# 29 instead of 31 coefficient tiles, three diagonal buffers, rectangle moves, low pairs' tiles first

### What does this kernel compute?

```python
def _cin_layer(x_prev, x0, W, b):
    return jnp.einsum('bik,bjk,hij->bhk', x_prev, x0, W) + b[None, :, None]
x1 = _cin_layer(inputs, inputs, W1, b1)     # inputs (512, 26, 32), W1 (128, 26, 26)
x2 = _cin_layer(x1, inputs, W2, b2)         # W2 (128, 128, 26)
res = jnp.concatenate([x1, x2], axis=1)
return jnp.sum(res, axis=-1)                # (512, 256)
```

### Which lines change?

The rows of `moments` that high tiles (126 of 128 rows used, 13 of these zeroed against single fields) and low tiles (120 of 128) left empty now take rows of inner triples: 8 pairs go to the low tiles, 13 pairs to the high tiles in place of the single fields once those have been moved away (`move_over` waits for `move_cross`), and 2 pairs to the end of the high tiles. 26 of 49 inner pairs are left, which need 3 tiles instead of 5. GpSimd has eight more small folds and more copies for the filled rows, fewer folds for the rest, and three memsets of `s` less. The inner moves are 7 rectangles instead of 17 row ranges for each chunk, the moves of single fields 3 instead of 11; for chunk 1 GpSimd issues part of the inner moves. The low tiles come first in `BATCHES` (12 batches instead of 13), and `x_diag` has three buffers instead of two. Plain changes of signatures and semaphores are left out below.

```diff
...
+def cut(pieces, row0, row1):
+    out = []
+    for row, n, p, q in pieces:
+        a, b = max(row, row0), min(row + n, row1)
+        if a < b:
+            out.append((a, b - a, p + a - row, q + a - row))
+    return out
 LOW_MOVED, HIGH_MOVED = LOW_ROWS, HIGH_ROWS
-LOW_K, HIGH_K = LOW_MOVED + AA, HIGH_MOVED + BB
-INNER = 5
+LOW_PLACE, HIGH_PLACE = LOW_MOVED + AA, HIGH_MOVED + BB
+INNER = 3
 AABB = AA + BB
+FIRST, OVER, LAST = 128 - LOW_PLACE, HALF, 128 - HIGH_PLACE
+START = FIRST + OVER
+REST = AABB - START - LAST
+A_FILL, A_OVER, A_REST = cut(A_PIECES, 0, FIRST), cut(A_PIECES, FIRST, START), cut(A_PIECES, START, AA)
+B_REST, B_FILL = cut(B_PIECES, 0, BB - LAST), cut(B_PIECES, BB - LAST, BB)
...
 SLOTS = S_INNER + INNER
-INNER_ROWS = AABB * HALF
-ROWS = [HIGH_K] * HALF + [LOW_K] * HALF + [128] * (INNER - 1) + [INNER_ROWS - 128 * (INNER - 1)]
+INNER_ROWS = REST * HALF
+ROWS = [128] * S_INNER + [128] * (INNER - 1) + [INNER_ROWS - 128 * (INNER - 1)]
...
-BATCHES = [(0, 3), (3, 6), (6, 9), (9, 11), (11, 13), (13, 16), (16, 19), (19, 22), (22, 24), (24, 26),
-           (26, 28), (28, 30), (30, 31)]
+BATCHES = [(13, 16), (16, 19), (19, 22), (22, 24), (24, 26), (0, 3), (3, 6), (6, 9), (9, 11), (11, 13),
+           (26, 28), (28, 29)]
 SLOTS_OF_PRODS = 3
-APART = 11
+DIAGS = 3
+APART = 10
 DEPTH = 3
...
             pass
-        x_diag = [sb(f"x_diag{slot}", [128, TB, GB, MC]) for slot in range(2)]
+        x_diag = [sb(f"x_diag{slot}", [128, TB, GB, MC]) for slot in range(DIAGS)]
         u_raw = sb("u_raw", [128, 6, H])
...
         high_bb = d[:, HALF:HALF + NA, high_at + 1 + AA:high_at + 1 + AABB]
-        INNER_AA, INNER_BB = S_INNER * H + NA * AABB, S_INNER * H + AA
+        INNER_AA, INNER_BB = S_INNER * H + NA - START * HALF, S_INNER * H + (AA - START) * HALF
+        OVER_AA = NA * H + ALONE - FIRST
+        FILL_AA, FILL_BB = (S_LOW + NA) * H + LOW_PLACE, HIGH_PLACE - (BB - LAST)
         def move_high(queue, c):
-            queue.dma_start(moments[c][HIGH_MOVED:HIGH_K, MC:MC + HALF, :],
+            queue.dma_start(moments[c][HIGH_MOVED:HIGH_PLACE, MC:MC + HALF, :],
                             moments[c][AA:AA + BB, 0:HALF, :]).then_inc(moved_high[c], 16)
+            queue.dma_start(moments[c][HIGH_PLACE:, MC:MC + HALF, :],
+                            moments[c][1 + AABB - LAST:1 + AABB, MC + HALF:MC + M, :]).then_inc(moved_high[c], 16)
+        def move_over(queue, c):
+            queue.wait_ge(moved_cross[c], 16 * CROSS_MOVES)
+            queue.dma_start(moments[c][ALONE:HIGH_ROWS, MC:MC + HALF, :],
+                            moments[c][1 + FIRST:1 + START, MC + HALF:MC + M, :]).then_inc(moved_over[c], 16)
         def move_low(queue, c):
-            queue.dma_start(moments[c][LOW_MOVED:LOW_K, HALF:M, :],
+            queue.dma_start(moments[c][LOW_MOVED:LOW_PLACE, HALF:M, :],
                             moments[c][0:AA, 0:HALF, :]).then_inc(moved_low[c], 16)
+            queue.dma_start(moments[c][LOW_PLACE:, HALF:M, :],
+                            moments[c][1:1 + FIRST, MC + HALF:MC + M, :]).then_inc(moved_low[c], 16)
         INNER_MOVES = []
-        for third in range(HALF):
-            at, end = AABB * third, AABB * (third + 1)
-            while at < end:
-                stop = min(end, (at // 128 + 1) * 128)
-                INNER_MOVES.append((third, at - AABB * third, at, stop - at))
-                at = stop
-        def move_inner(queue, c):
-            high = MC + HALF
-            for third, row, at, n in INNER_MOVES:
-                queue.dma_start(inner[c][at % 128:at % 128 + n, at // 128, :],
-                                moments[c][1 + row:1 + row + n, high + third, :]).then_inc(moved_inner[c], 16)
+        at = 0
+        while at < INNER_ROWS:
+            stop = min(INNER_ROWS, (at // 128 + 1) * 128)
+            pair, third = START + at // HALF, at % HALF
+            pairs, thirds = (stop - at) // HALF, HALF
+            if third or not pairs:
+                pairs, thirds = 1, min(HALF - third, stop - at)
+            INNER_MOVES.append((pair, pairs, third, thirds, at))
+            at += pairs * thirds
+        def move_inner(queue, c, m0, m1, moved):
+            for pair, pairs, third, thirds, at in INNER_MOVES[m0:m1]:
+                source = moments[c][1 + pair:1 + pair + pairs, MC + HALF + third:MC + HALF + third + thirds, :]
+                queue.dma_start(inner[c][at % 128:at % 128 + pairs * thirds, at // 128, :], source
+                                ).then_inc(moved, 16)
...
                                 alone[:, MC + 2 * i:MC + 2 * i + 2, :]).then_inc(moved_cross[c], 16)
-            for i in range(9):
-                queue.dma_start(second[c][HALF * i:HALF * (i + 1), :],
-                                alone[:, MC + 4 + i, :]).then_inc(moved_cross[c], 16)
-        CROSS_MOVES = 11
+            queue.dma_start(second[c][0:9 * HALF, :],
+                            alone[:, MC + 4:MC + 13, :]).then_inc(moved_cross[c], 16)
+        CROSS_MOVES = 3
+        HALF_MOVES = len(INNER_MOVES) // 2
...
             sp.dma_start(b2_raw[:, :], b2).then_inc(small_loaded, 16)
+            sp.wait_ge(diag_zeroed, 3)
             for t in range(2, BLOCKS):
-                sp.wait_ge(filled, BLOCK_FILL[t - 2] + FILLS)
+                sp.wait_ge(filled, BLOCK_FILL[max(t - DIAGS, 0)] + FILLS)
                 load_diag(sp, t, 0, GB, diag_loaded[t])
...
             sp.wait_ge(kept, END_FILL)
+            move_low(sp, 1)
             move_high(sp, 1)
-            move_low(sp, 1)
-            move_inner(sp, 1)
+            move_inner(sp, 1, 0, HALF_MOVES, moved_inner[1])
             for c in range(CHUNKS):
...
             nc.gpsimd.memset(x_diag[1][:, :, :, :], 0.0).then_inc(diag_zeroed, 1)
+            nc.gpsimd.memset(x_diag[2][:, :, :, :], 0.0).then_inc(diag_zeroed, 1)
...
             pool.wait_ge(w_split, 3)
-            nc.gpsimd.memset(s[:, 0:S_LOW, ALONE:HIGH_MOVED], 0.0).then_inc(placed, 1)
-            nc.gpsimd.memset(s[:, 0:S_LOW, HIGH_K:], 0.0).then_inc(placed, 1)
-            nc.gpsimd.memset(s[:, S_LOW:S_INNER, LOW_K:], 0.0).then_inc(placed, 1)
             nc.gpsimd.memset(s[:, SLOTS - 1, ROWS[-1]:], 0.0).then_inc(placed, 1)
             pool.wait_ge(kept, C_FILL + HALF)
-            nc.gpsimd.tensor_copy(s[:, S_LOW:S_LOW + NA, LOW_MOVED:LOW_K], d[:, 0:NA, 0:AA]).then_inc(placed, 1)
-            nc.gpsimd.tensor_copy(s[:, NA:HALF, HIGH_MOVED:HIGH_K], d[:, NA:HALF, AA:AB_AT]).then_inc(placed, 1)
+            nc.gpsimd.tensor_copy(s[:, S_LOW:S_LOW + NA, LOW_MOVED:LOW_PLACE], d[:, 0:NA, 0:AA]).then_inc(placed, 1)
+            nc.gpsimd.tensor_copy(s[:, NA:HALF, HIGH_MOVED:HIGH_PLACE], d[:, NA:HALF, AA:AB_AT]).then_inc(placed, 1)
             nc.gpsimd.tensor_copy(s[:, 0:HALF, 0:1], d[:, 0:HALF, high_at:high_at + 1]).then_inc(placed, 1)
...
                                   ).then_inc(placed, 1)
-            nc.gpsimd.tensor_copy(sums(S_INNER * H, AABB, NA, 0, AA),
-                                  d[:, HALF:HALF + NA, high_at + 1:high_at + 1 + AA]).then_inc(placed, 1)
-            nc.gpsimd.tensor_copy(sums(S_INNER * H + NA * AABB, AABB, NB, AA, BB),
-                                  d[:, HALF + NA:M, high_at + 1 + AA:high_at + 1 + AABB]).then_inc(placed, 1)
-            fold(nc.gpsimd, INNER_AA, AABB, A_PIECES, HALF, high_y, 1, NB, high_aa)
-            fold(nc.gpsimd, INNER_BB, AABB, B_PIECES, HALF + NA, high_y, NB, 1, high_bb).then_inc(inner_folded, 1)
+            pairs_at = high_at + 1
+            high_a, high_b = d[:, HALF:HALF + NA, pairs_at:], d[:, HALF + NA:M, pairs_at:]
+            nc.gpsimd.tensor_copy(s[:, S_LOW:S_LOW + NA, LOW_PLACE:], high_a[:, :, 0:FIRST]).then_inc(placed, 1)
+            nc.gpsimd.tensor_copy(s[:, 0:NA, ALONE:HIGH_ROWS], high_a[:, :, FIRST:START]).then_inc(placed, 1)
+            nc.gpsimd.tensor_copy(s[:, NA:HALF, HIGH_PLACE:], high_b[:, :, AABB - LAST:AABB]).then_inc(placed, 1)
+            fold(nc.gpsimd, OVER_AA, H, A_OVER, HALF, high_y, 1, NB, high_aa)
+            fold(nc.gpsimd, FILL_AA, H, A_FILL, HALF, high_y, 1, NB, high_aa)
+            fold(nc.gpsimd, FILL_BB, H, B_FILL, HALF + NA, high_y, NB, 1, high_bb).then_inc(fill_folded, 1)
+            nc.gpsimd.tensor_copy(sums(S_INNER * H, 1, NA, 0, AA - START, HALF), high_a[:, :, START:AA]
+                                  ).then_inc(placed, 1)
+            pool.wait_ge(fill_folded, 1)
+            own(nc.gpsimd, OVER_AA, H, high_aa[:, :, 0:START], FIRST)
+            own(nc.gpsimd, FILL_AA, H, high_aa[:, :, 0:FIRST])
+            own(nc.gpsimd, FILL_BB, H, high_bb, BB - LAST).then_inc(fill_ready, 1)
+            nc.gpsimd.tensor_copy(sums(S_INNER * H + NA, 1, NB, AA - START, BB - LAST, HALF),
+                                  high_b[:, :, AA:AABB - LAST]).then_inc(placed, 1)
+            fold(nc.gpsimd, INNER_AA, 1, A_REST, HALF, high_y, 1, NB, high_aa, HALF)
```

(49 more changed lines are left out.)

### What does the profiler show before the change?

The page is one execution under the profiler, slowest core; times in us unless marked ns, Lnnn a source line. Parts: engine busy times, 40 slices in busy tenths (PEclk is TensorE's granted clock), DMA queues, the critical chain, the costliest instruction groups (busy, mean ns, idle before and its releaser), DMA issues.

```text
span 93.6 us, 3136 instructions
## 1 busy us (share of the span) xinstructions
PE 89.9 (96%) x1295; PEld 86.1 (92%) x1295; DVE 75.1 (80%) x186; ACT 66.9 (71%) x137; POOL 33.8 (36%) x72
## 2 busy tenths in 40 slices
PE   5999999999999999999999999999999999999980
PEld 5999999999999999999999999999988889888870
DVE  1698979999999999999999919602599959996630
ACT  3216879999995766789676686678999669980630
POOL 6000000000994993029999994000069800000000
PEclk9999999999999999999999999999999999999998
DMA  1999997350000003519967834000019543122211
GB/s 48 285 259 375 399 346 198 94 148 0 11 0 0 0 7 94 134 46 200 198 122 198 182 125 116 7 0 7 0 39 174 76 103 81 49 66 93 74 56 56
DMA packets 6730, 10.45 MB, mean 112 GB/s; under 512 B 1898, under 2 KB 4975, under 8 KB 6618
## 3 DMA queue, kind: packets, MB, share of 16 engines
q1 hardware_dynamic: 4908, 8.15, 30.8%
q0 software_dynamic: 1344, 1.65, 8.2%
q10 hardware_dynamic: 464, 0.44, 1.8%
HBM read 6.76 MB, written 0.52 MB: 78 GB/s over the span
## 4 chain that ended last, share of the span: by engine, by line
PE 96%; DVE 1%; issue 0%; DVEq 0%
PE ps L551 48%; PE ps L634 14%; PE ps L637 7%; PE ps L585 5%; PE ps L586 4%; PE ps L587 4%; PE ps L537 4%; PE ps L600 4%; PE ps L615 3%; PE ps L643 1%; PE ps L642 1%; PE ps L641 1%; DVE res L518 0%; DVE still L419 0%; DVEq L517 0%
## 5 line engine op out<-in xcount | busy, mean ns | idle before, releaser
L551 PEld LDWEIGHTS ps<-x_diag,prods 64*92 64x92 f32 (+1 forms) x1024 | 44.9, 163 | 0.6 <-issue 0.4
L551 PE MATMUL ps<-x_diag,prods 64*92 64x54 f32 (+1 forms) x1024 | 45.3, 246 | 0.0
L669 ACT ACTIVATE moments<-ps 105x432 f32<-105x432 f32 (+1 forms) x64 | 30.9, 526 | 16.0 <-PE ps L551 16.0
L527 DVE TENSOR_TENSOR value<-moments,value 126x768 fp32r<-126x768 f32 (+3 forms) x20 | 15.9, 846 | 6.8 <-ACT value L708 6.8
L634 PE MATMUL ps<-value,coef_hi 126*128 126x512 f32 (+2 forms) x56 | 20.1, 402 | 0.0
L708 ACT ACTIVATE value<-moments 126x768 fp32r<-126x768 f32 (+3 forms) x20 | 14.2, 760 | 0.6 <-PE ps L637 0.6
L415 DVE TENSOR_TENSOR prods<-x_ring 128x672 f32<-128x672 f32 (+1 forms) x17 | 13.7, 808 | 0.0
L408 DVE TENSOR_TENSOR prods<-x_ring 128x448 f32<-128x448 f32 (+1 forms) x17 | 10.0, 589 | 4.3 <-DMA x_ring<-x_ext 4.3
L634 PEld LDWEIGHTS ps<-value,coef_hi 126*128 126x128 f32 (+2 forms) x56 | 10.5, 188 | 2.4
L685 ACT ACTIVATE d<-ps 128x352 f32<-128x352 f32 x26 | 10.4, 506 | 0.1
L300 POOL DMA_DIRECT2D second<-moments x18 | 9.1, 515 | 0.0
(11 more groups left out here) (63 smaller groups left out, 106.8 us busy)
## 6 DMA issues: line engine op xcount, KB each, us to landing
x_ring<-x_ext SPq DMA_DIRECT2D x7, 288.0 KB, 4.3
x_diag<-x_cols SPq DMA_DIRECT2D x24, 54.0 KB, 2.1
w_raw<-w_t SPq DMA_DIRECT2D x1, 896.0 KB, 9.7
w_raw<-w_t SPq DMA_DIRECT2D x1, 768.0 KB, 7.4
out_t<-res SPq DMA_DIRECT2D x4, 128.0 KB, 1.8
inner<-moments POOLq DMA_DIRECT2D x9, 49.0 KB, 4.2
inner<-moments SPq DMA_DIRECT2D x9, 49.0 KB
u_raw<-w_t SPq DMA_DIRECT2D x1, 384.0 KB, 7.5
```

The costliest lines, as they stand in the source:

```text
L527: nc.vector.tensor_tensor(place[:, :, 1, :], values(c, u0, u1), place[:, :, 0, :].bitcast(F32), ALU.subtract).then_inc(value_lo_ready, 1)
L551: last = nc.tensor.matmul(bank(n + r)[0:out_rows, i * WIDTH:(i + 1) * WIDTH], prods[t % SLOTS_OF_PRODS][rows, g, columns], x_diag[t % 2][r ...
L669: nc.scalar.activation(moments[t // 4][0:rows, MC * half:MC * (half + 1), b0:b0 + NB_BANK], bank(n)[0:rows, 0:PER_BANK * WIDTH].rearrange( ...
```

### How long did it take before?

| | before |
|---|---|
| time, median of 3 runs | 96.06 us (95.27 to 96.14) |
| the profiled execution's own time | 95.4 us |
| span of the profiled execution | 93.6 us |
| PE busy | 89.9 us, 96% of the span |
| PE weight load busy | 86.1 us, 92% |
| DVE busy | 75.1 us, 80% |
| ACT busy | 66.9 us, 71% |
| GpSimd (POOL) busy | 33.8 us, 36% |
| chain that ended last | PE 96%, DVE 1% |

### Did it help?

Change in run time: +4.5%.

The changed kernel takes 100.41 us (median; 99.83 to 100.68) against 96.1 us for the kernel before: ratio 1.045, 95% interval 1.040 to 1.050, so 4.3 us slower. The profiled execution took 100.64 us, its span is 98.8 us.

What follows compares the result with a forecast made beforehand. The prediction took PE to bound the kernel from end to end; 0.23 us of transposes and 1.4 us of multiplication pairs gave 1.6 us less, with nothing added beside PE holding it back: 94.4 us, range 93.6 to 95.6 us.

Steps and rivals of the forecast that it cites:

- only work taken from PE or a new wait put on it moves the end: Whole kernel: PE bounds it, 96% of the chain that ended last, its only wait 1.1 us at the start.
- The sum on PE: Transposes and last stage: two fewer coefficient tiles save 0.23 us of transposes and 1.4 us of multiplication pairs, 1.6 us together.
- fuller tiles add nothing: PE's matmuls: filling the remaining tiles to 128 rows adds no PE time, because their columns stay the same.
- GpSimd's extra folds hold nothing back: Before the transposes: 2 us more of small copies and folds, ending near 38 us; PE began transposes at 40.28 us.
- The rival named as strongest: Before the transposes: two GpSimd copies or folds stretched by 7.2 us, PE waits 2.4 us, about 96.9 us; no separate chance.
- The step that failed: Chunk 1's moves, last stage: fewer and larger, low tiles need two transfers, single-field row needed five batches later; no wait priced.
- the third diagonal buffer frees nothing: Loads of `x_diag`: a third buffer gains no time, since PE never waited for one.

### Why was the prediction wrong?

It forecast 94.4 us (93.6 to 95.6), faster; the kernel took 100.41 us, 4.3 us slower than before.

The main cause: two new waits of PE in the last stage, 1.6 and 2.5 us, together 4.2 us, for two transfers that move rows of chunk 1 between partitions just ahead of that stage: 8 rows of triples that fill the low tiles, and 13 rows that go over the single fields. With both left out PE waited for neither and the kernel took 95.83 us, 4.6 us less. The times follow the waits: 95.83 us with none, 96.95 us and 1.2 us of waiting with the fill alone left out, 100.41 us and 4.2 us with both transfers in. With the rows over the single fields alone left out it took 96.98 us (a single time) and PE waited 1.7 us in its profile, so the loss hangs on both together and not on one.

What makes them late is above all the place of the fill. With eight rows of 12 KB, instead of 13 KB, moved between spread partitions, and the rows over the single fields kept, the kernel took 96.3 us and PE waited 0.6 us. Between eight neighbouring partitions at either end the fill's rows landed one after another until 79.1 us; spread they had landed by 75.0 us. The jam also held up the single fields, which now head a chain of two moves: the last transfer of them took 11.4 us to land, and 6.3 us beside the spread fill.

Point by point:

- That only work taken from PE or a new wait put on it moves the end was right, and the new wait came.
- The sum on PE, 1.6 us less (two transposes 0.22 us, four pairs 1.4 us), was nearly right. The transposes took 3.31 instead of 3.53 us. In the run with neither transfer, from the first matmul of the last stage to the last of PE it took 23.4 us (66.44 to 89.82) instead of 24.6 us (66.30 to 90.93), 1.2 us less. That fuller tiles add nothing was right: matmuls of 120, 126 and 128 rows with 512 columns all took 0.39 to 0.40 us.
- That GpSimd's extra folds hold nothing back was right, with the term a little mis-sized: they ended at 39.31 us, not near 38, and 0.9 us of this is the later start of the coefficients. The rival named as strongest, two of GpSimd's copies or folds stretched, did not occur: the first copy took 3.46 us, as it had taken 3.96 us before. Its sum was also out of step with the rest, as it set out from 35.5 us and not from the 38 us of the forecast; from 38 us the same stretch would have ended near 45 us and cost PE nearly 5 us.
- The step that failed is the one on chunk 1's moves: they "become fewer and larger, and the low tiles that come first need only two transfers; the row that waits for the single fields is needed five batches later". It put the wait of PE for chunk 1's moves at nothing, from counts of transfers and batches and without a landing time; the wait was 4.2 us. The bytes are the same as before, 1,443 KB for a chunk (before 273 + 364 + 637 + 169, after 364 + 104 + 273 + 26 + 338 + 169 + 169). But the first tile now waits for 468 KB instead of 273, and part of it goes through eight partitions. In the kernel before, ACT took the high rows at 76.40 us, 8 us after the first issue, with no wait for a transfer, though they had landed only at 75.2 us, and it waited 2.8 us for the inner triples at the end, which the ring of value tiles hid: chunk 1's moves had little to spare. The single fields landed at 79.4 us there too, but were needed only at 87.7 us; the change made that landing the start of another move.
- That the third diagonal buffer frees nothing was wrong as a statement on the change. The kernel before did not wait for one, but with two buffers the changed kernel waited 2.3 us for a load and took 113.68 us; about 10 of the 13.3 us more are the granted clock of 0.51 that followed the wait (a block of 256 matmuls took 21.4 us instead of 11.3). SyncE took 5.8 us over four loads that it issued in 2.0 us before, at the time of chunk 0's moves. Which of these moves held it up is not shown.

What stays open: with no waits left the kernel took 95.83 us, not 94.4. In the profiles the third group of matmuls, the coefficients, began 0.5 to 1.1 us later in the kernel after and in the runs with three buffers than in the profile before (16.2 us), and 1.5 us later with two buffers, so the third buffer is not the reason; since the profiled execution before (95.4 us) was itself 0.7 us under its median, no cause is claimed for this. The old order of batches, high tiles first, was not tried with the new moves, nor the fill with only its source or only its destination spread, nor apart from the other buffer that the spread fill went to.

### What carries over to other kernels?

The moves inside the memory were priced here by the partitions they touch and by what lands beside them, and not by their number or their bytes, which were the same 1,443 KB before and after: eight rows in neighbouring partitions delayed what was issued around them. When empty rows of a tile are to be filled, ask when each row has landed and what the first consumer now waits for; 1.6 us saved on a busy engine is soon spent. A move that nobody waited for has no visible cost in the profile before; look up its landing time before making another move depend on it.

### What did the runs show of the hardware?

- Eight rows of 13 KB from partitions 1 to 8 to 120 to 127 landed one after another over 3.8 us; eight rows of 12 KB between spread partitions landed within 0.5 us. Both were one transfer.
- The two late transfers together made PE wait longer (4.2 us) than the sum of what each did alone (1.2 us for the rows over the single fields, 1.7 us for the fill).
- In two profiles a wait of PE was followed by a lower clock. A wait of 2.3 us in the midst of matmuls was followed by 21 us at a granted clock of 0.51, that is the lower level of 1.2 GHz. A wait of 1.7 us ahead of chunk 1's tiles, in the kernel without the rows over the single fields, was followed by 3.4 us at a granted clock of 0.50, the same level. The waits of 1.6 and 2.5 us in the kernel after were followed by no such fall in its profile.
